# A two-layer conv and mixture-of-experts kernel: five operations in another place in the engines' orders

**Trace summary.** The page is one execution under the profiler, slowest core; times in us unless marked ns, Lnnn a source line. Parts: engine busy times, 40 slices in busy tenths (PEclk is TensorE's granted clock), DMA queues, the critical chain, the costliest instruction groups (busy, mean ns, idle before and its releaser), DMA issues.

```text
span 1452.0 us, 19812 instructions
## 1 busy us (share of the span) xinstructions
PE 1275.7 (88%) x6474; PEld 593.5 (41%) x6474; DVE 1155.3 (80%) x2573; ACT 581.7 (40%) x1094; POOL 688.9 (47%) x675
## 2 busy tenths in 40 slices
PE   2687899999999999999999999999999999877144
PEld 1333344444444444444444444444444444333133
DVE  2467788888888888888888889898888998864664
ACT  1333344444444444444444444444544444432210
POOL 1334445545555455455455455554554544433254
PEclk9899999999999999999999999999999999999557
DMA  2000022222122222211222221222222111113710
GB/s 51 15 15 16 15 59 59 58 59 57 46 59 58 59 59 59 50 46 40 56 59 58 59 58 45 59 59 59 59 59 52 37 43 44 44 44 96 153 28 15
DMA packets 208853, 74.97 MB, mean 52 GB/s; under 512 B 138574, under 2 KB 208270, under 8 KB 208750
## 3 DMA queue, kind: packets, MB, share of 16 engines
q1 hardware_dynamic: 207469, 72.10, 20.3%
q0 software_dynamic: 1024, 1.57, 0.4%
q10 hardware_dynamic: 256, 0.03, 0.0%
HBM read 22.84 MB, written 50.86 MB: 51 GB/s over the span
## 4 chain that ended last, share of the span: by engine, by line
PE 28%; issue 28%; POOL 27%; DVE 12%; ACT 3%; SPq 1%; DMA 0%; POOLq 0%; DVEq 0%; ACTq 0%
PE banks L1152 11%; PE banks L1253 7%; POOL hat_tiles L432 7%; PE banks L1126 4%; POOL hat L424 4%; POOL hat_tiles L424 4%; POOL hat L432 3%; DVE z_half L787 3%; PE banks L1242 3%; ACT pair_tiles L567 2%; POOL gate_part L455 2%; POOL gate_part L461 2%; POOL gate_part L464 1%; DVE rl L818 1%; POOL ln_mean L416 1%
## 5 line engine op out<-in xcount | busy, mean ns | idle before, releaser
L1152 PE MATMUL banks<-pair_tiles,conv_w 128*128 128x512 f32 x1260 | 617.0, 598 | 9.2 <-DVE pair_tiles L774 8.0
L787 DVE TENSOR_TENSOR z_half<-banks,pair_tiles 128x512 f32<-128x512 f32 x512 | 327.7, 682 | 79.5 <-PE banks L1242 79.3
L1152 PEld LDWEIGHTS banks<-pair_tiles,conv_w 128*128 128x128 f32 x1260 | 219.1, 192 | 159.6 <-issue 123.8
L1253 PE MATMUL banks<-z_half,expert_pair_w 128*64 128x512 f32 x1024 | 249.3, 605 | 4.1 <-DVE z_half L787 4.1
L432 POOL TENSOR_TENSOR hat<-hat,ln_rstd 128x1024 f32<-128x1024 f32 x64 | 121.8, 1903 | 208.5 <-DVE ln_rstd L755 208.5
L416 POOL TENSOR_TENSOR ln_mean<-ln_sum,one_over_c 128x16 f32<-128x16 f32 x128 | 28.3, 221 | 339.3 <-DVE ln_sum L734 339.3
L742 DVE TENSOR_REDUCE ln_var<-square 128x16 f32<-128x1024 f32 x128 | 155.1, 1212 | 19.4 <-ACT square L540 19.3
L1242 PE MATMUL banks<-gate_c,spread 128*128 128x512 bf16 x512 | 157.3, 383 | 10.1 <-DVE z_half L787 9.6
L567 ACT ACTIVATE pair_tiles<-banks 64x512 f32<-64x512 f32 x256 | 151.5, 592 | 23.4 <-PE banks L1126 14.8
L432 POOL TENSOR_TENSOR hat_tiles<-hat_tiles,ln_rstd 128x1024 f32<-128x1024 f32 x64 | 121.6, 1900 | 12.2 <-DVE ln_rstd L755 12.2
L540 ACT ACTIVATE square<-hat_tiles 128x1024 f32<-128x1024 f32 x64 | 67.6, 1057 | 148.9 <-POOL hat_tiles L424 145.1
(11 more groups left out here) (187 smaller groups left out, 1458.0 us busy)
## 6 DMA issues: line engine op xcount, KB each, us to landing
pair_tiles<-in_x SPq DMA_DIRECT2D x32, 512.0 KB, 5.3
out_x<-x_t SPq DMA_DIRECT2D x32, 512.0 KB, 3.3
kept_rows<-x_t SPq DMA_DIRECT2D x64, 256.0 KB, 5.2
kept_rows<-hat SPq DMA_DIRECT2D x64, 256.0 KB, 3.4
pair_tiles<-in_L_ffn_weight SPq DMA_DIRECT2D x1, 2080.0 KB
conv_w<-in_L_conv_W SPq DMA_DIRECT2D x4, 80.0 KB, 2.6
bias_rest<-in_L_ffn_expert_b ACTq DMA_DIRECT2D x16, 2.0 KB
conv_w<-in_L_conv_W SPq DMA_DIRECT2D x4, 64.0 KB, 2.5
```

What stands on the lines that cost most here:

```text
L787: nc.vector.tensor_tensor(z_half[(2 * k + p) % Z_BUFS][:, :], g_ps[p], halves(dup_c[n][p], k // EPAIRS), ALU.mult).then_inc(s_z, 1)
L1152: last = mm(conv_ps[l][:, :, lo:hi], conv_w[l][:, tap, :], src[:, :, lo + d:hi + d], start=(i == 0), stop=(i == len(SHIFTS) - 1))
L1253: mm(ffn_ps[hb][C * p:C * p + C, :], expert_pair_w[:, a, :], z_half[(2 * k + p) % Z_BUFS][:, :], start=False, stop=(a == EPAIRS - 1), skip ...
```

**Timings so far.**

- median of 3 runs: 1452.87 us (1452.71 to 1453.18)
- the profiled execution: time / span: 1453.71 us / 1452.0 us
- TensorE busy, whole span: 1275.7 us (88%)
- VectorE / GpSimd / ScalarE busy: 1155.3 (80%) / 688.9 (47%) / 581.7 us (40%)
- TensorE busy in 450 to 700 us: 245.45 of 250 us
- mean granted clock: 0.959 of full speed (1.00 from 100 to 1330 us)
- VectorE: a sum (L734), a sum of squares (L742), a carry row (L774): 1213, 1212, 683 ns
- GpSimd: a centring (L424) or a scaling (L432): about 1.9 us

**Computes.**

```python
x = x + conv_scan(layer_norm(x), W0)        # row r: new = row + relu(conv1d(previous new, 9 taps))
t = tokens(x)
t = t + top2_of_8(layer_norm(t))            # router, softmax over the best two of 8 experts, 64x64 each
x = rows(t)
x = x + conv_scan(layer_norm(x), W1)
t = tokens(x)
t = t + pick_8_tokens_for_each_of_32_experts(layer_norm(t))   # logits over 1024 tokens' blocks, then a small MLP
```

**Patch.** Five operations stand elsewhere in the lists. `sums(0)` moves ahead of `carry_row(1, 0)` on VectorE and `centre(0)` ahead of `scale(3)` on GpSimd. `deviation(2)` goes between the two `dup_evac` of ScalarE. `inverse(2)` goes ahead of `carry_row(0, 1)`. `choose_two` is cut in two parts with `carry_row(1, 1)` between them. `squares` waits for the sum of squares of whichever `squares` stood before it in the list, found by a note instead of a table, with the same order as before. On TensorE the first `gate_spread` of each half waits for its half of the gates, and a re-setting of the shared banks' reader at the start of an iteration is gone.

```diff
 # GpSimd
                 centre(2, t, par)
+                centre(0, t, par)
                 scale(3, t, par)
-                centre(0, t, par)
                 scale(2, t, par)
                 gates(t, par)
 # ScalarE
                 dup_evac(0, t, par)
+                deviation(2, t, par)
                 dup_evac(1, t, par)
-                deviation(2, t, par)
                 route_evac(t, par)
 # VectorE
                 sums_of_squares(3, t, par)
+                sums(0, t, par)
                 carry_row(1, 0, L_CONV1, t, par)
                 scaled(4, t, par)
                 inverse(3, t, par)
                 sums_of_squares(2, t, par)
                 scaled(5, t, par)
+                inverse(2, t, par)
                 carry_row(0, 1, L_CONV0, t, par)
-                inverse(2, t, par)
                 scaled(6, t, par)
-                sums(0, t, par)
                 scaled(7, t, par)
-                choose_two(t, par)
+                choose_first(t, par)
+                carry_row(1, 1, L_CONV1, t, par)
+                choose_second(t, par)
                 shares(t, par)
-                carry_row(1, 1, L_CONV1, t, par)
 # VectorE, inside the choice: part 0 ends with the first maximum, part 1 begins with the masking of it
+                if part == 0:
...
+                    first_max(lg, rs[0], first)
+                else:
+                    step(lambda a: v.scalar_tensor_tensor(out=lg2[:, a, :], in0=first[:, a, :], scalar=-BIG, in1=lg[:, a, :],
+                                                          op0=ALU.mult, op1=ALU.add))
+                    first_max(lg2, rs[1], second)
 # TensorE, gate_spread and the start of an iteration
+                if a == 0:
+                    pe.wait_ge(s_gate_c, 2 * q + hb + 1)
...
-                q = t - (L_LOGIT + 1)
-                if runs(q):
-                    reader[0], reader[1] = (s_logit_sb, q + 1), (s_logit_sb, q + 1)
```

More of the change, by code:

```diff
@@ L52 @@
 LN_LAG2 = (L_CONV0, L_ROUTE, L_LN2, L_LOGIT)
-SQUARE_ORDER = (1, 3, 2, 0)
 DEPTH = L_LOGIT
@@ L311, in all_iterations @@
                 iteration(t, t % 2)
[L313 to L318, removed]
-                if runs(q):
-                    return other, q
-            return None, None
         def ln_source(l, n):
@@ L529, in y_evac @@
                     nc.scalar.activation(halves_rows(y_c[l], hb), turn_ps[hb], ACT.Copy).then_inc(s_y_c[l], 1)
+            previous = [None]
             def squares(l, t, par):
@@ L535, in squares @@
                 act.wait_ge(s_centred[l], q + 1)
-                other, last = squares_before(l, t)
-                if other is not None:
+                if previous[0] is not None:
+                    other, last = previous[0]
                     act.wait_ge(s_var[other], last + 1)
+                previous[0] = (l, q)
                 nc.scalar.activation(square[:, :, :], ln_out(l, n), ACT.Square, scale=C ** -0.5
@@ L794, in _, with choose @@
             ROUTER_STEPS = 24
-            def choose_two(t, par):
+            def choose(part, t, par):
                 q = t - L_ROUTE
@@ L800, in choose_two @@
                     return
-                count = [0]
+                count = [10 * part]
                 lg, eq, first, lg2, key, second = rl[0], rl[1], rl[2], rl[3], rl[4], rl[5]
@@ L822, in first_max @@
                                                    ALU.is_equal))
[L824 to L837, removed]
+                if part == 0:
+                    dve.wait_ge(s_route, q + 1)
+                    wait(dve, s_gate_part, q)
+                    by_column = turn_ps[1].rearrange("p (f x c e) -> p x c f e", f=2, x=2, c=4)
+                    for hb in range(2):
+                        v.tensor_tensor(lg[:, half[hb], :].rearrange("p (i f) e -> p i f e", f=2),
+                                        by_column[:, hb, :, :, 0:N_E],
+                                        router_bias[:, :].unsqueeze(1).unsqueeze(1).to_broadcast([P, 4, 2, N_E]), ALU.add
+                                        ).then_inc(s_route_sb, 1)
+                    dve.wait_ge(s_route_sb, 2 * (q + 1))
+                    first_max(lg, rs[0], first)
[3 more added lines that the diff above has]
+                    first_max(lg2, rs[1], second)
+                    v.tensor_tensor(rs[4][:, :], rs[1][:, :], rs[0][:, :], ALU.subtract).then_inc(s_diff, 1)
@@ L839, in shares, with choose_first, choose_second @@
+            def choose_first(t, par):
+                choose(0, t, par)
+            def choose_second(t, par):
+                choose(1, t, par)
             def shares(t, par):
```

**Effect.** The edit saved 1.4% of the run time.

The changed kernel takes 1432.87 us (median of 4, 1430.01 to 1434.20) against 1452.98 us; the ratio is 0.9859, with a 95% interval of 0.9842 to 0.9876. That is 20.1 us or 1.4% less. The prediction was 1447 us with a range of 1437 to 1458.

A forecast was written before the change was run, and what follows sets the result against it. TensorE was taken to bound the kernel; 0.65 us gained less 0.5 us lost gives 0.15 us an iteration, times 30, 4.5 us, plus 1 or 2 us in the fill: 1447 us, range 1437 to 1458.

The forecast's parts named there:

- the gain of an iteration: On TensorE, the waits before hat3_turn's second half and before carry_turn(1) go: about 0.65 us an iteration.
- the gain while the pipeline fills: In the iterations that fill the pipeline: 1 or 2 us more gained in all.
- What bounds the kernel: TensorE bounds the kernel: busy 245.45 of 250 us in the steady part, some 0.7 us of an iteration idle.
- VectorE stands still behind GpSimd: In the choice, L818 took 2.47 us for two, standing still until GpSimd's scale(2) ended; the move takes this away.
- the wait before hat3_turn's second half: On TensorE, 0.46 us idle until VectorE has read the route logits (L828); counted as gain.
- the wait before carry_turn(1): On TensorE, about 0.2 us waiting for carry_row(1,1), now done last; counted as gain.
- the shares, about 2.5 us earlier: On VectorE, shares come about 2.5 us earlier, but this buys nothing directly as TensorE does not wait for the gates.
- The cost of an iteration: Before route, a stall of about 0.5 us: norm 2's variance comes about 0.85 us later and ScalarE's copies wait.
- The steady sum: Gain of 0.65 us less cost of 0.5: 0.15 us an iteration, times 30, 4.5 us.
- TensorE does not wait for the gates: On TensorE, gates are not waited for, so shares about 2.5 us earlier buy nothing directly.
- The strongest way to the other side: Copies wait 0.9 us instead of 0.5 for the late variance: net loss 0.25 us an iteration, 1460 us; slower given 0.20.
- The best case: The variance is in time, the whole 0.65 us an iteration counts, and the time is about 1434 us.

**Why the direction was right and the size was not.**

The time came down by 20.1 us where 6 were forecast, and it lies below the range of 1437 to 1458 us. The step that failed is the gain of an iteration: it was put at 0.65 us and was 1.20. The second is the gain while the pipeline fills, put at 1 or 2 us and in fact 7.8.

The main cause of the 20.1 us is the move of sums(0), the sum of the next x rows, out of the place right before the choice of experts. It took 1.21 us of VectorE's work away from there, and it took GpSimd's centring and scaling, which follow that sum, away from the choice, where VectorE had stood still behind them. With the sum alone moved the kernel took 1412.72 us against 1452.11. The other four moves and TensorE's small changes together gave part of that back.

In TensorE's list `dup_turn` and `hat3_turn` transpose the rows for the router and for the logits, `carry_turn(1)` the rows of the second convolution, `ffn_turn` the experts' sums. An iteration is the time from one router product (`route`) to the next in the steady part: 39.04 us before, 38.44 after.

**What bounds the kernel.** That TensorE bounds the steady part, and that only its waits count, held. Every steady difference was found as a wait on TensorE that came or went.

**VectorE stands still behind GpSimd.** Held, and it was worth more than forecast. With only scale(2) and centre(0) exchanged on GpSimd, so that the two comparisons of the choice meet one of them instead of one after the other, they took 0.74 instead of 2.47 us, and the kernel 1437.49 us against 1454.49. The Trainium skill, in "SBUF — State Buffer", section "Who interferes with whom", says that a VectorE instruction with two inputs in SBUF contends with a GpSimd instruction that reads SBUF; the "Summary: rules for kernel authors" of the same page adds that the second one to issue blocks fully until the first finishes. The traces agree: two such comparisons take 0.35 us when GpSimd is idle, and in the kernel before each ended just behind the GpSimd operation under way at its start (rows in the last section). The products of the gates, which have one input in PSUM, take 1.27 us for two at 755.80 us of the kernel before, beside centre(0), and 1.28 us at 753.48 us with GpSimd idle.

**The gain of an iteration was put at 0.65 us; this is the step that failed.** It was 1.20 us. The prediction read the wait before hat3_turn's second half as 0.46 us, the idle time that the row prints. From start to start it was 0.67 us. It put the wait before carry_turn(1) at 0.2 us; it was 0.30. And it left out ffn_turn, whose transposes waited another 0.23 us (with carry_turn(1)'s own second half) because VectorE came late to the additions. The first wait came of the sum right before the choice, for it went when the sum was moved and stayed when only the two GpSimd operations were exchanged. The other two are one thing: VectorE reached the end of its iteration late. The prediction said that the shares, about 2.5 us earlier, would buy nothing directly. But a carry row, a sum of squares and the additions stand behind them, and TensorE waits for those. Exchanging the two GpSimd operations, which left the wait before hat3_turn's second half where it was, gave 0.54 us an iteration by this way alone. The 2.5 us themselves were not reached in the changed kernel: the last operation of the shares starts 9.24 us behind route's start instead of 10.26, as the carry row and VectorE's 1.16 us wait for the convolution now stand before it; with the sum alone moved it is 7.39 us.

**The cost of an iteration was put at 0.5 us.** It was 0.61 us: 0.40 before route and 0.21 at the expert products. The chain was as forecast: scaled(4) late, inverse(3) held by centre(0) (its first operation 0.60 instead of 0.17 us), the variance late, ScalarE waiting 0.66 us between the copies. Putting back the deviation alone did not recover it, since inverse(2), ahead of carry_row(0,1), then made scaled(6) late: the iteration stayed at 38.44 us. With both back it was 38.04 us and the kernel 1424.16 us; this pair of moves costs 0.40 us an iteration. The other 0.2 us belong to the centring placed ahead of scale(3): with the sum alone moved the iteration was 37.82 us against 38.04 us with both.

**The steady sum.** 0.65 less 0.5, 0.15 us an iteration, should have been 1.20 less 0.61, 0.59 us. Both terms were near one another, so an error of half a microsecond in the one made the difference four times as large. The 26 iterations behind the 6th route gave 13.8 us, 0.53 us on average: some gave 0.4 us, and the last ones, in which the pipeline begins to drain, differ among themselves.

**The filling pipeline was put at 1 or 2 us; it was 7.8 us.** While it fills, TensorE does wait for the gates. TensorE's timeline of the kernel before, in the iteration behind the third route, has these rows:

```profile
141.12 1.15 PE L1126 MATMUL banks<-ident,pair_tiles 128*128 128x128 f32 x8 [2.41 <-ACT pair_tiles L615]
145.93 0.62 PE L1216 MATMUL banks<-ident_bf,gate_part 128*128 128x128 bf16 x8 [0.78 <-POOL gate_part L464]
147.56 0.61 PE L1228 MATMUL banks<-gate_c,bias_bd 128*128 128x512 bf16 x2 [1.01 <-ACT gate_c L624]
```

"TensorE does not wait for the gates" was read from the steady part and used for the whole. In that iteration the last operation of the shares started at 141.11 us before and at 135.97 us after, and the fourth route came 5.1 us earlier. Exchanging the two GpSimd operations alone brought the 6th route 3.0 us forward, from 245.42 to 242.47 us.

**The carry row inside the choice.** No gain in the steady part (38.44 and 38.45 us with and without), and the kernel with it put back took 1429.15 us. That it costs some 3.5 us in fill, drain and tail is what the traces show (spans of 1430.4 and 1426.9 us); the times alone do not separate it clearly.

**The two other cases.** The strongest way to the other side, 1460 us, was a stall before route of 0.9 instead of 0.5 us. The stall was 0.61 us, a little more than forecast, and the gain it was to outweigh was twice as large. The best case, 1434 us, was that the variance would be in time and the whole 0.65 us would count. The measured 1432.87 us is near it by coincidence: the variance was late, and ScalarE waited 0.66 us for it.

**What was not timed by itself.** TensorE's two small changes have not been tried alone (the wait for the gates by halves and the dropped re-setting of the banks' reader); the changed kernel with the deviation and the Newton step back has them, the kernel before with only the sum and the centring moved does not, and both have an iteration of 38.04 us. In the fill the first of them is 1.9 us behind at the 6th route, which is about what its carry row inside the choice costs there (2.0 us), so nothing points to an effect of TensorE's changes.

**What to carry to other kernels.**

A small operation on VectorE with both inputs in SBUF should not stand where GpSimd runs long ones back to back; moving either side by one place can be worth more than the operation's own time. Follow everything behind an operation that comes earlier on an engine that works through a fixed list before saying that it buys nothing, and do it once for the steady part and once for fill and drain. A gain and a cost of similar size are measured start to start, not by the printed idle time, as their difference carries both errors; and moves that arrive together are best timed apart, since here one of five was worth more than all five.

**What the runs showed of the hardware that was not expected.**

How much two short VectorE operations lose depends on when the second of them starts. The 2.47 us of the kernel before are two comparisons of some 0.2 us each, and taken one by one each was held by a single GpSimd operation. GpSimd's timeline and VectorE's:

```profile
756.26 1.90 POOL L424 TENSOR_TENSOR hat_tiles<-pair_tiles,ln_mean 128x1024 f32<-128x1024 f32 x1
758.12 1.90 POOL L432 TENSOR_TENSOR hat_tiles<-hat_tiles,ln_rstd 128x1024 f32<-128x1024 f32 x1
```

```profile
757.64 0.61 DVE L818 TENSOR_TENSOR rl<-rl,rs 128x64 f32<-128x64 f32 x1
758.17 1.94 DVE L818 TENSOR_TENSOR rl<-rl,rs 128x64 f32<-128x64 f32 x1
```

The first comparison started during centre(0), which ended at 758.16 us, and was through at 758.25. The second started at 758.17, 0.05 us after scale(2) had started, and ended at 760.11, with scale(2), which ended at 760.02. So 0.4 us went on the rest of the first GpSimd operation and 1.7 us on the whole of the next; every steady iteration of the kernel before shows the same 2.47 us. With the two GpSimd operations exchanged, nothing followed centre(0) at once: the first comparison took 0.61 us again and the second 0.21 us.

TensorE's printed idle time understates a wait: [0.46] before hat3_turn's second half stood for 0.67 us from start to start, and waits inside a group (ffn_turn, 1.22 us for eight transposes against 1.08 after) print none at all.
